# Gathered rows through DRAM: x0, its transpose and the diagonal blocks are loaded from there, and TensorE turns only the first rows

### Which function is being tuned?

```python
e = jnp.stack([tbl_0[ids[:, 0]], ..., tbl_38[ids[:, 38]]], axis=1)      # (1024, 39, 16)
def _cin_layer(X0, Xi, W, b):
    Wr = W.reshape(H, F0_, Fi)
    return jnp.einsum('hjk,bjd,bkd->bhd', Wr, X0, Xi) + b[None, :, None]
for W, b in Ws:                                   # three layers, H = 128
    Xi = _cin_layer(X0, Xi, W, b)
    res.append(Xi.sum(axis=2))
z = jnp.concatenate(res, axis=1)
h = jnp.concatenate([z, dense_ctx], axis=1)
h = jnp.maximum(h @ W_top1 + b_top1, 0.0)
h = jnp.maximum(h @ W_top2 + b_top2, 0.0)
y = h @ W_top3
```

### Which lines change?

The gathered rows are stored to DRAM twice: as they are (`rows_by_field`), and, after GpSimd has reordered them with d ahead of the fields, as `rows_by_d`. From the first, x0's rows of each chunk are loaded, 39 fields and then the first 26 of them a second time. From the second, `x0_t` and the diagonal blocks are loaded. The transposes in the loop, their PSUM banks and ScalarE's copies out of them are gone; two places of the ring of six banks stay empty. Block 0's first rows are still turned by TensorE, for chunk 0 of layer 0.

```diff
+BY_D_AT, BY_D_AT_0 = CHUNK_SLOTS + 34, 2 * CHUNK_SLOTS + 1
+TWICE = 26
...
+            def store_rows(k):
...
+                sp.dma_start(block_at(rows_d, k, 0, [[F * D, P], [1, F * D]]), rows).then_inc(rows_out, 16)
+
+            def store_by_d(k):
+
+                sp.wait_ge(by_d_set, k + 1)
+                sp.dma_start(block_at(by_d_d, k, 0, [[F * D, P], [1, F * D]]),
+                             emb_by_d[:, :, :].rearrange("p d f -> p (d f)")).then_inc(by_d_out, 16)
+
+            def load_x0(k, c):
+
+                sp.wait_ge(rows_out, 16 * (k + 1))
+                if not (once(k) and k == 0):
+                    sp.nop(nofuse=True)
+                    sp.wait_ge(z_set, UNITS * (CHUNKS * (k - 1) + c + 1))
+                at = CHUNK // D * F * D * c
+                cols = slice(CHUNK * c, CHUNK * (c + 1))
+                sp.dma_start(x0[0:F, cols].rearrange("f (b d) -> f b d", d=D),
+                             block_at(rows_d, k, at, [[D, F], [F * D, CHUNK // D], [1, D]])).then_inc(x0_in[c], 16)
+                sp.dma_start(x0[F:F + TWICE, cols].rearrange("f (b d) -> f b d", d=D),
+                             block_at(rows_d, k, at, [[D, TWICE], [F * D, CHUNK // D], [1, D]])
+                             ).then_inc(x0_twice_in[c], 16)
+
+            def load_x0_t(k, c):
...
+                sp.dma_start(x0_t[:, TPC * c:TPC * (c + 1), 0:F],
+                             block_at(by_d_d, k, P * TPC * F * c, [[F, P], [P * F, TPC], [1, F]])
+                             ).then_inc(x0_t_in[c % 2], 16)
...
                 for r in range(TILE_ROWS):
                     rows = slice(D * r, D * r + D)
                     sp.dma_start(x0_diag[rows, TPC * (c % 2):TPC * (c % 2 + 1), r, 0:F],
-                                 x0_t[rows, TPC * c:TPC * (c + 1), 0:F]).then_inc(diag_in[c % 2], 16)
+                                 block_at(by_d_d, k, F * (P * TPC * c + D * r), [[F, D], [P * F, TPC], [1, F]])
+                                 ).then_inc(diag_in[c % 2], 16)
...
                 for t in range(UNITS):
                     shift(sp, k, c, t, range(COPIES))
+                    if c == 0 and t in (1, 3, 5):
+                        load_x0(k, 1 + t // 2)
+                    if t == 1:
+                        load_x0_t(k, c)
                     if t == 2:
                         diagonal(k if c > 0 else k - 1, (c - 1) % CHUNKS)
...
+                    if c == CHUNKS - 1 and not last:
+                        if t == 4:
+                            store_rows(k + 1)
+                        if t == 5:
+                            store_by_d(k + 1)
+                        if t == 6:
+                            load_x0(k + 1, 0)
+
+            store_rows(0)
             next_ids(1)
+            store_by_d(0)
+            load_x0(0, 1)
+            load_x0_t(0, 0)
...
+            def by_d(k):
...
+                gp.tensor_copy(emb_by_d[:, :, :], rows.rearrange("p (f d) -> p d f", d=D)).then_inc(by_d_set, 1)
...
-                    if prepares and p - 2 in TURN_AT:
-                        turned(k + 1, TURN_AT.index(p - 2))
...
-                if u == X0_TURN_AT:
...
-                    for t in range(TPC):
-                        ins = pe.transpose(fields_bank(k, c)[:, P * t:P * t + PAIRS], x0_copies[:, c % 2, P * t:P * (t + 1)],
-                                           ident_sb[0:PAIRS, 0:PAIRS])
-                    ins.then_inc(x0_turned, 1)
...
-                    if prepares and p in TURN_AT:
-                        turn(k + 1, TURN_AT.index(p))
```

More of the change, by code:

```diff
@@ L61 @@
 CROSS_FIRST = 5
+BY_D_FIRST = 1
 Z_AT, Z_HI_AT, Z_LO_AT, SUM_AT = -8, -5, -4, 4
-X0_TURN_AT, X0_T_AT, X1_HI_AT, X1_LO_AT = 1, 3, 35, 36
+X1_HI_AT, X1_LO_AT = 35, 36
 Y_AT = [42, 46, 50, 55] + [BANKS * (s + 2) + 4 for s in range(4, TILES)]
@@ L68 @@
 ETR = 4
-TURN_AT = [2 * CHUNK_SLOTS + x for x in (7, 11, 15, 19)]
+BY_D_AT, BY_D_AT_0 = CHUNK_SLOTS + 34, 2 * CHUNK_SLOTS + 1
+TWICE = 26
 GATHER_FROM, GATHER_STEP = 3 * CHUNK_SLOTS - 8, 3
@@ L92 @@
 BUSY_TURNED, BUSY_FIRST = 4, 4
-FIELD_TURN_AT = [CHUNK_SLOTS * c + X0_TURN_AT for c in range(CHUNKS)]
+EMPTY_AT = (SLOTS // 2 - 1, SLOTS - 1)
 RING_USERS = []
@@ L100 @@
     RING_USERS.append(("bank", _p))
[L101 to L104, removed]
+    if _p in EMPTY_AT:
+        RING_USERS.append(("empty", _p))
 assert len(RING_USERS) % T_RING == 0
@@ L147, in cin_tower @@
         emb = sb("emb", [P, F * D])
+        emb_by_d = sb("emb_by_d", [P, D, F])
+        rows_d = nc.dram_tensor("rows_by_field", (BLOCKS, BLOCK_ROWS, F * D), F32)
+        by_d_d = nc.dram_tensor("rows_by_d", (BLOCKS, BLOCK_ROWS, D * F), F32)
         x0 = sb("x0", [2 * F, BLOCK_COLS])
@@ L258, in cin_tower @@
         emb_turned = sem("emb_turned")
-        x0_set = sem("x0_set")
-        x0_twice = sem("x0_twice")
+        by_d_set = sem("by_d_set")
+        rows_out = sem("rows_out")
+        by_d_out = sem("by_d_out")
+        x0_in = [sem(f"x0_in{i}") for i in range(CHUNKS)]
+        x0_twice_in = [sem(f"x0_twice_in{i}") for i in range(CHUNKS)]
+        x0_t_in = [sem(f"x0_t_in{i}") for i in range(2)]
         copies_in = [sem(f"copies_in{i}") for i in range(2)]
         shifted_in = [sem(f"shifted_in{i}") for i in range(A_RING)]
-        x0_turned = sem("x0_turned")
-        x0_t_set = sem("x0_t_set")
         z_set = sem("z_set")
@@ L302, in cin_tower @@
         top3_banks = (ps_y, ps_t[1])
+        fields_bank = ps_t[FIRST_FIELDS]
         block = ctx.enter_context(nc.Block())
[L306 to L312, removed]
         def layer0_at(p):
@@ L337, in copies_by, with x0_by, x0_t_by @@
             return 16 * COPIES * (2 * k + c // 2 + c % 2)
+        def x0_by(k, c):
+            return 16 * (k + 1) if c > 0 else 16 * k
+        def x0_t_by(k, c):
+            return 16 * (2 * k + c // 2 + 1)
         def pair_products(eng, k, c, t):
@@ L414, in next_ids, with block_at @@
                 sp.dma_start(ids_cur[:, :], src).then_inc(ids_in, 16)
+            def block_at(t, k, at, steps):
+                sp.nop(nofuse=True)
+                first = t[bass.ds(k, 1)].offset + at if not once(k) else P * F * D * k + at
+                return bass.AP(t, first, steps)
+            def store_rows(k):
+                if once(k) and k == 0:
+                    for part in range(COPIES):
+                        sp.wait_ge(emb_first_in[part], 16 * (PARTS[part + 1] - PARTS[part]))
+                    rows = emb_first
+                else:
+                    sp.wait_ge(emb_in, 16 * F * k)
+                    rows = emb[:, :]
+                sp.dma_start(block_at(rows_d, k, 0, [[F * D, P], [1, F * D]]), rows).then_inc(rows_out, 16)
@@ new lines, in load_x0_t @@
+            def load_x0_t(k, c):
+                chunk = CHUNKS * k + c
+                sp.wait_ge(by_d_out, 16 * (k + 1))
+                if not (once(chunk) and chunk < CHUNKS):
+                    sp.nop(nofuse=True)
+                    sp.wait_ge(dve_steps, DVE_UNITS * TPC * (chunk - CHUNKS + 1))
+                    sp.nop(nofuse=True)
+                    sp.wait_ge(act_scaled, len(ACT_BANKS) * TPC * (chunk - CHUNKS + 1))
+                sp.dma_start(x0_t[:, TPC * c:TPC * (c + 1), 0:F],
+                             block_at(by_d_d, k, P * TPC * F * c, [[F, P], [P * F, TPC], [1, F]])
+                             ).then_inc(x0_t_in[c % 2], 16)
@@ L416, in diagonal @@
             def diagonal(k, c):
                 chunk = CHUNKS * k + c
-                sp.wait_ge(x0_t_set, chunk + 1)
+                sp.wait_ge(by_d_out, 16 * (k + 1))
                 sp.nop(nofuse=True)
@@ L425, in diagonal @@
                     sp.dma_start(x0_diag[rows, TPC * (c % 2):TPC * (c % 2 + 1), r, 0:F],
-                                 x0_t[rows, TPC * c:TPC * (c + 1), 0:F]).then_inc(diag_in[c % 2], 16)
+                                 block_at(by_d_d, k, F * (P * TPC * c + D * r), [[F, D], [P * F, TPC], [1, F]])
+                                 ).then_inc(diag_in[c % 2], 16)
             def chunk_inputs(k, c):
                 chunk = CHUNKS * k + c
-                if c == 0:
-                    sp.wait_ge(x0_set, ETR * (k + 1))
-                    sp.dma_start(x0[F:2 * F, :], x0[0:F, :]).then_inc(x0_twice, 16)
+                last = once(k) and k == BLOCKS - 1
+                sp.wait_ge(x0_in[c], x0_by(k, c))
                 if not (once(chunk) and chunk < 2):
-                    sp.wait_ge(x0_turned, chunk - 1)
                     sp.nop(nofuse=True)
@@ L440, in chunk_inputs @@
                                  x0[0:F, CHUNK * c:CHUNK * (c + 1)]).then_inc(copies_in[c % 2], 16)
-                if c == 0 or once(chunk) and chunk == 1:
-                    sp.wait_ge(x0_twice, 16 * (k + 1))
-                    sp.nop(nofuse=True)
+                sp.wait_ge(x0_twice_in[c], x0_by(k, c))
+                sp.nop(nofuse=True)
                 for t in range(UNITS):
                     shift(sp, k, c, t, range(COPIES))
```

(90 more changed lines are left out.)

### Where does the old version spend its time?

How to read it: one execution, slowest core, us unless ns; L and a number is a source line. 1 busy time by engine, 2 the same in 40 slices (tenths; PEclk the granted TensorE clock), 3 DMA queues, 4 the chain that set the end, 5 groups by cost and what they waited for, 6 DMA issues and landing times. The chain is left out here.

```text
span 1327.1 us, 26021 instructions
## 1 busy us (share of the span) xinstructions
PE 1256.7 (95%) x5796; PEld 1012.9 (76%) x5796; DVE 1129.8 (85%) x2799; ACT 1071.0 (81%) x3087; POOL 892.8 (67%) x790
## 2 busy tenths in 40 slices
PE   0799999999999999999999999999999999999999
PEld 0377777877778787887778777887778877887776
DVE  0479999799988998899997999889988999989980
ACT  3269889789877898789887898788887999879872
POOL 7678769775886668784787659875686845544420
PEclk9989999999999999999999999999999999999999
DMA  7132133121322123221322223221331212211100
GB/s 237 19 90 70 37 80 75 47 62 49 75 66 52 49 63 77 57 57 39 86 68 50 53 52 81 64 54 37 77 76 47 62 44 79 62 53 44 38 17 1
DMA packets 77588, 81.06 MB, mean 61 GB/s; under 512 B 39259, under 2 KB 45999, under 8 KB 76850
## 3 DMA queue, kind: packets, MB, share of 16 engines
q1 hardware_dynamic: 65386, 74.00, 19.8%
q0 software_dynamic: 12032, 5.13, 3.5%
HBM read 11.96 MB, written 0.00 MB: 9 GB/s over the span
## 5 line engine op out<-in xcount | busy, mean ns | idle before, releaser
L683 ACT ACTIVATE terms<-ps_t,x_t 128x128 f32<-128x128 f32 x2560 | 866.2, 558 | 127.2 <-PE ps_t L1072 71.8
L857 DVE SCALAR_TENSOR_TENSOR dve_sum<-ps_t,x_t,dve_sum 128x128 f32<-128x128 f32 x1920 | 546.9, 344 | 78.3 <-PE ps_t L1072 72.0
L1070 PE MATMUL ps_t<-w_hi,x_hi 128*128 128x512 f32 (+1 forms) x1280 | 526.0, 411 | 17.3 <-DVE terms L857 6.3
L1071 PE MATMUL ps_t<-w_lo,x_hi 128*128 128x512 f32 (+1 forms) x1280 | 498.6, 390 | 5.1 <-issue 5.1
L1072 PE MATMUL ps_t<-w_hi,x_lo 128*128 128x512 f32 (+1 forms) x1280 | 498.9, 390 | 0.0
L360 POOL TENSOR_TENSOR z_lo<-z,z_hi 117x512 fp32r<-117x512 f32 (+1 forms) x216 | 280.9, 1301 | 258.9 <-ACT z_hi L627 256.8
L832 DVE TENSOR_REDUCE x<-terms 128x64 f32<-128x1408 f32 x256 | 412.3, 1611 | 0.0
L489 POOL DMA_INDIRECT emb<-in_tbl,ids_cur x273 | 266.5, 976 | 58.9 <-issue 45.8
L1070 PEld LDWEIGHTS ps_t<-w_hi,x_hi 128*128 128x128 f32 x1280 | 241.7, 189 | 79.7 <-DVE terms L857 14.8
L350 POOL TENSOR_TENSOR z<-x_shifted,x_copies 117x512 f32<-117x512 f32 x215 | 280.0, 1302 | 28.4 <-DMA x_shifted<-x 27.4
L1072 PEld LDWEIGHTS ps_t<-w_hi,x_lo 128*128 128x128 f32 x1280 | 241.0, 188 | 57.5 <-issue 6.1
(11 more groups left out here) (148 smaller groups left out, 693.6 us busy)
## 6 DMA issues: line engine op xcount, KB each, us to landing
x_shifted<-x SPq DMA_DIRECT2D x651, 78.0 KB
x_copies<-x SPq DMA_DIRECT2D x93, 78.0 KB
emb<-in_tbl,ids_cur POOLq DMA_INDIRECT x273
x_diag<-x_t SPq DMA_DIRECT2D x256, 9.8 KB
y_sb<-in_w SPq DMA_DIRECT2D x1, 2496.0 KB, 10.0
w_sb<-in_w SPq DMA_DIRECT2D x1, 2496.0 KB, 16.2
x<-x SPq DMA_DIRECT2D x8, 312.0 KB
z_lo<-z_hi POOLq DMA_DIRECT2D x32, 78.0 KB
```

Source lines behind the costliest of these rows:

```text
L683: ins = act.activation(terms[:, s % 2, :, JB * n + x], ps_t[place_of("bank", p)][:, H * x:H * (x + 1)], ACT.Copy, scale=x0_t[:, s, j:j + 1])
L857: dve.scalar_tensor_tensor(to, t_j, x0_t[:, s, j:j + 1], b1_sb[:, :] if n == 0 else mine, ALU.mult, ALU.add).then_inc(dve_steps, 1)
L1070: pe.matmul(ps, x1_hi[:, cols], w1_hi[:, js], start=True, stop=False)
L1071: pe.matmul(ps, x1_hi[:, cols], w1_lo[:, js], start=False, stop=False)
```

### How fast was the old version?

| | before |
| --- | --- |
| time, median of 3 runs | 1,326.89 us (1,326.43 to 1,328.93) |
| the profiled execution: its time, its span | 1,328.99 us, 1,327.1 us |
| TensorE busy | 1,256.7 us (95%) |
| VectorE busy | 1,129.8 us (85%) |
| ScalarE busy | 1,071.0 us (81%) |
| GpSimd busy | 892.8 us (67%) |
| mean granted TensorE clock | 0.996 |
| packets of the hardware DMA queue | 65,386, 74.00 MB, 19.8% of 16 engines' span |

### Faster or slower?

The kernel now needs 1.6% less time.

The changed kernel took 1,305.32 us (1,304.42 to 1,309.45, 4 runs) where the kernel before took 1,326.66 us in the same session: 21.3 us less, a ratio of 0.9841 with a 95% interval of 0.9829 to 0.9853.

What follows compares the result with a forecast made beforehand. The prediction took TensorE to bound the kernel where the change acts (busy 156.51 of 160 us): 35.4 x 0.8 = 28 us gained, 2 us lost in the first block, 1,327 - 28 + 2 = 1,301 us, range 1,288 to 1,330 us.

Steps and rivals of the forecast that it cites:

- main mechanism: In the blocks: TensorE is the bound, so time taken from its stream shortens a block almost by as much.
- 35.4 us in all out of that stream: TensorE's stream: transposes of x0_copies (18.6 us) and of emb for blocks 1 to 7 (16.8 us) leave it.
- VectorE takes back a fifth: In the blocks: VectorE, at 143.6 of some 155.6 us, takes back a fifth in bank waits, leaving 28 of 35.4 us.
- GpSimd room: GpSimd, each block: one added reordering of 128x624 fits in its idle 41 us of 160.
- 2 us lost in the first block: First block, chunk 1: its shifts wait for a store, GpSimd's reordering and a load, 2 us lost.
- The rival, issues that grow with their pieces and make the kernel slower: DMA issuing queue: over 44 us needed per 39 us chunk, 5.5 us lost in each of 31, about 1,460 us; slower 0.22.

### Why was the prediction right?

The forecast was 1,301 us with a range of 1,288 to 1,330 us, and faster; the measured time is 1,305.3 us. Its direction and its main mechanism held. One term was much too large, some waits and stalls were in no step, and a loss that it expected was not seen. These errors nearly cancel, so that the sum came within 5 us of the median is in part luck.

**The main cause.** TensorE sets the pace of the blocks, and 59 groups of four transposes no longer stand in its stream, which is 25.0 us of it by the starts of its matmuls. With those transposes alone put back, unread and in their old places in the ring of banks, the changed kernel took 1,330.9 us, no less than the kernel before (1,325.5 us beside it), and its blocks lost 18.6 of the 23.7 us that the change had gained there. With ScalarE's copies alone put back, 45.1 us of its time, it took 1,309.4 us, and its middle blocks were as short as without them (149.7 us). So the gain is TensorE's, and ScalarE's relief is worth nothing that shows in the blocks.

**"35.4 us in all out of that stream": too much.** This was the busy time of the two groups. The stream's starts say 25.0 us: 28 groups at 0.44 us and 31 at 0.41 us. A group listed as busy for 0.60 us lets the next matmul start after 0.35 us, and only 0.09 us come on top as that matmul then takes longer. This is the mis-sized term: busy time counts the end of a group, which runs under the next instruction. (The 35.4 us also hold one group ahead of the blocks, which went as well.)

**"VectorE takes back a fifth", 7 us: about that much, but mostly not VectorE's own.** TensorE's waits for VectorE rose by 7.3 us (6.3 to 13.6 us), and those for a small transfer that GpSimd issues by 4.7 us (1.4 to 6.1 us). The forecast had given GpSimd room, from its 41 us of idle time in 160; but in the slots with gathers it is full (no pause above 0.3 us), and there the transfer is late. Sent two slots sooner, it took the changed kernel to 1,297.3 us, 8.0 us less, and the waits for VectorE fell to 7.0 us with it. So most of that rise hung on the transfer, and that it equals the forecast's 7 us is luck. The kernel before gained 4.1 us by the same edit, so about half of the 8.0 us was lost before the change too; that the change gave back the other half is not shown, as the profiled spans differ by 9.1 and 7.0 us.

**Stalls that no step had.** Against this, 6.5 us of TensorE's stalls at the start of the loop's body went, and 2.1 us of its waits for banks that turned rows had held. The sum by the trace: 25.0 + 6.5 + 2.1 + 0.8 (fewer waits for ScalarE's terms) - 7.3 - 4.7 = 22.4 us, where the blocks of the two profiled executions differ by 23.7 us, their spans by 24.5 us and the medians by 21.3 us. The terms come from one execution of each.

**"2 us lost in the first block": not seen.** The first bank's matmul came 0.9 us sooner, and the first block took 141.8 us instead of 144.2 us. But the granted clock was 0.50 from 69 to 78 us in the profiled execution of the kernel before and 1.00 after, so neither difference is shown to be a gain of the change. What the traces do show is that the store and load ahead of chunk 1 held nothing up: the first transfers of its shifted copies were issued at 66.5 us, against 66.8 us before.

**The rival, issues that grow with their pieces and make the kernel slower: it did not happen.** (On top of the forecast its 170 us, 31 chunks at 5.5 us, would have given 1,471 us, not 1,460.) Issues of the changed kernel (ns min/median/max, first and last start in us):

```profile
L458 SPq DMA_DIRECT2D x<-rows_by_field x31: 317/338/1217, 60.4 to 1078.5; - x31
L460 SPq DMA_DIRECT2D x<-rows_by_field x31: 548/680/804, 60.9 to 1079.0; - x31
```

An issue of 1,248 pieces of 64 bytes held the queue for 0.338 us, and the one behind it, of 832 pieces, for 0.680 us; one of 39 pieces of 2 KB takes 0.747 us. The Trainium skill says in "DMA: Bandwidth & Descriptors", section "Anatomy of one DMA — SWDGE (gpsimd) path", that many descriptors can be emitted before the incremental cost shows. That is about transfers that GpSimd issues; these, on the SyncE queue, agree in that the issue of more pieces was the shorter one. With the loads cut to a few pieces in five of eight blocks the kernel took 1,305.6 us, so their traffic costs nothing that shows either.

### What carries over to other kernels?

Price what leaves a full TensorE by the distance from its start to the next start, and add what its neighbour gains; the busy time of the groups of short matmuls was some 40% too high here (35.4 us for 25.0 us). When an engine that sets the pace gets shorter work, look at the fullest stretch of each other engine, not at its share of the span: GpSimd, 69% busy, was late in one stretch of each block, and moving one transfer by two slots brought 8.0 us in the changed kernel and 4.1 us in the kernel before. Many small loads were a fair price here for work on a full engine, as they were issued early enough that TensorE shows no wait for them.

### What did the hardware show besides?

The instruction queue moved 1.05 MB in 64 packets in each of the three kernels with transposes in the loop, and 0.29 MB in 18 packets in each of the four without. The page of the kernel before and that of the changed one (packets, MB, share):

```profile
q8 instruction: 64, 1.05, 0.3%
```

```profile
q8 instruction: 18, 0.29, 0.1%
```

TensorE's stalls on "issue", at the start of five of the loop's six passes, went with it: 6.5 us before, none after. With the transposes put back, the 1.05 MB came back, but only one such stall, of 2.3 us. That the shorter body is fetched less often is a guess that no run tests.

The start-up met the lower clock in some executions, and the profiled one of the kernel before is among them (0.50 from 69 to 78 us). Two of the changed kernel's four runs had a mean granted clock of 0.999 or 1.000 and took 1,304.4 us; the one with 0.992 took 1,309.5 us. In the profiled run with ScalarE's copies, TensorE's granted clock was 0.50 between 66 and 80 us; TensorE had waited 43.0 us for gathered rows and was then at work with pauses of at most 0.4 us until the clock fell, at about 61 us. A difference of 4 us between these kernels is therefore read from the blocks, not from a median alone.
